# A gated attention and expert kernel: the last normed rows' stores waited for at the first gather, the search begun with the ones alone

**Profiler page.** The page is one execution under the profiler, slowest core; times in us unless marked ns, Lnnn a source line. Parts: engine busy times, 40 slices in busy tenths (PEclk is TensorE's granted clock), DMA queues, the critical chain, the costliest instruction groups (busy, mean ns, idle before and its releaser), DMA issues.

```text
span 1847.9 us, 28897 instructions
## 1 busy us (share of the span) xinstructions
PE 1711.2 (93%) x10635; PEld 868.1 (47%) x10636; DVE 1298.7 (70%) x2157; ACT 1144.0 (62%) x1744; POOL 768.9 (42%) x681
## 2 busy tenths in 40 slices
PE   7778888888578999999999999999999999999998
PEld 4345555544463444444444444444444444444443
DVE  5788888745578776768667776776777677675660
ACT  2377667766126874775686477568647746874650
POOL 2166666664222442444344243434424443452312
PEclk8579999988799999999999999999999999999999
DMA  4344444334323634654362464446246444524103
GB/s 165 72 114 127 127 127 127 104 139 150 104 70 96 217 115 114 171 154 114 92 195 84 117 171 152 114 104 198 75 117 179 149 103 114 189 64 115 45 1 46
DMA packets 126101, 223.18 MB, mean 121 GB/s; under 512 B 16602, under 2 KB 62042, under 8 KB 125966
## 3 DMA queue, kind: packets, MB, share of 16 engines
q1 hardware_dynamic: 111630, 187.82, 33.0%
q0 software_dynamic: 14336, 33.56, 9.4%
HBM read 174.00 MB, written 33.55 MB: 112 GB/s over the span
## 4 chain that ended last, share of the span: by engine, by line
PE 66%; DVE 4%; ACT 2%; issue 1%; POOL 1%; DMA 0%; POOLq 0%; ACTq 0%; DVEq 0%
PE p_results L2445 12%; PE p_results L2447 12%; PE p_results L2446 12%; PE p_products L2427 10%; PE p_products L2430 10%; PE p_products L2429 10%; PE p_tokens_T L2407 1%; ACT hidden_hi L1818 1%; ACT hidden L1818 1%; ACT weights_scanned L128 0%; PE p_tokens_T L2366 0%; DVE carried L2010 0%; PE p_tokens_T L2391 0%; ACT down_weights_hi L1793 0%; DVE onehot_p L2093 0%
## 5 line engine op out<-in xcount | busy, mean ns | idle before, releaser
L2445 PE MATMUL p_results<-down_weights_hi,hidden_hi 128*128 128x512 f16 x1024 | 388.1, 379 | 1.0 <-DVE hidden_lo L2157 1.0
L2447 PE MATMUL p_results<-down_weights_hi,hidden_lo 128*128 128x512 f16 x1024 | 388.1, 379 | 0.0
L2446 PE MATMUL p_results<-down_weights_lo,hidden_hi 128*128 128x512 f16 x1024 | 388.1, 379 | 0.0
L1818 ACT ACTIVATE hidden_hi<-hidden,b_scaled,relu_scale 128x512 f16<-128x512 f32 x256 | 206.5, 807 | 254.0 <-DVE hidden L2134 194.5
L2427 PE MATMUL p_products<-token_blocks_hi,up_blocks_hi 128*128 128x512 f16 x896 | 340.2, 380 | 11.3 <-DVE token_blocks_lo L2223 4.2
L2430 PE MATMUL p_products<-token_blocks_hi,up_blocks_lo 128*128 128x512 f16 x896 | 340.1, 380 | 0.0
L2429 PE MATMUL p_products<-token_blocks_lo,up_blocks_hi 128*128 128x512 f16 x896 | 340.1, 380 | 0.0
L2157 DVE TENSOR_TENSOR hidden_lo<-hidden,hidden_hi 128x512 f16<-128x512 f32 x256 | 211.4, 826 | 92.2 <-ACT hidden L1818 91.8
L480 POOL TENSOR_TENSOR probs<-exps,probs 128x512 f16<-128x512 f32 x160 | 188.7, 1183 | 120.5 <-ACT probs L528 118.9
L1693 POOL DMA_INDIRECT out_rows<-results,index_scatter x64 | 114.3, 1787 | 228.5 <-ACT results L1849 182.8
L1818 ACT ACTIVATE hidden<-hidden,b_scaled,relu_scale 128x512 f32<-128x512 f32 x256 | 204.7, 799 | 0.0
(11 more groups left out here) (383 smaller groups left out, 3231.9 us busy)
## 6 DMA issues: line engine op xcount, KB each, us to landing
weights_raw<-in_w SPq DMA_DIRECT2D x128, 512.0 KB, 5.1
weights_scanned<-in_w SPq DMA_DIRECT2D x118, 512.0 KB, 4.3
x_in<-in_x SPq DMA_DIRECT2D x8, 1024.0 KB, 5.2
x_rows<-in_x SPq DMA_DIRECT2D x8, 1024.0 KB, 6.5
q_stack<-q_hi SPq DMA_DIRECT2D x64, 128.0 KB, 2.9
out_rows<-x_rows SPq DMA_DIRECT2D x8, 1024.0 KB, 4.4
normed_rows<-x_normed SPq DMA_DIRECT2D x7, 1024.0 KB, 4.6
q_stack<-q_lo SPq DMA_DIRECT2D x32, 128.0 KB, 3.0
```

The source lines that it names most:

```text
L1818: done = act.activation(rows_of, hid[:, k, :], ACT.Relu, scale=relu_scale[:, bass.ds(e, 1)], bias=b1s[:, bass.ds(e * FC + chunk, 1)])
L2445: pe.matmul(py[:, t, :], high[:, tok], w2h[:, at, :], start=begin, stop=False)
L2446: pe.matmul(py[:, t, :], high[:, tok], w2l[:, at, :], start=False, stop=False)
L2447: done = pe.matmul(py[:, t, :], low[:, tok], w2h[:, at, :], start=False, stop=end)
```

**Timings so far.**

- median of three runs: 1850.02 us
- the profiled execution: 1849.63 us
- its span, first to last instruction: 1847.9 us
- PE, DVE, ACT, POOL busy: 93%, 70%, 62%, 42% of the span
- mean granted TensorE clock: 0.964 of full

**Reference program.**

```python
x = x + tanh(g_xattn) * cross_attention(layernorm(x), ctx)      # 16 heads, 154 context rows
xf = layernorm(x)                                               # 4096 rows, "normed rows"
scores = softmax(xf @ router_w + router_b)                      # 4096 x 8 experts
G, idx = top_k(scores.T, 1024)                                  # each expert takes its 1024 best rows
h1 = relu(xf[idx] @ w1 + b1)                                    # 512 -> 2048, per expert
eo = h1 @ w2 + b2                                               # 2048 -> 512
x = x + tanh(g_ffn) * zeros.at[idx].add(eo * G)
```

**Patch.** The store semaphore `s_xn2st` moves into `keep`, and the wait for it moves from SP's end in the first block to POOL, just ahead of the first gather. `x_in` and `x_normed2` become the two halves of `tokens_T`, which moves into `keep` as well. In the second block POOL raises `w_lo` and `expert_added` first, makes `ones` alone, and raises the new `ones_ready`; PE begins the search on that. DVE no longer waits at its start. The transpose of b1 is put behind PE's count of round 1, into the PSUM tile `py`, and DVE's reduction of b1 into round 2, ahead of scale step 0. The waits for `consts_ready` stand now on PE ahead of the powers of round 4 and on DVE behind the search. The idle products take `ones` on both sides.

```diff
--- before.py
+++ after.py
@@ -145,10 +145,9 @@
         logits = sb("router_logits", [P, NT, E])
         lmax, lsum = sb("logit_max", [P, NT]), sb("exp_sum", [P, NT])
         id16 = sb("identity_half", [P, P], F16)
-        xin = sb("x_in", [P, TT, D])
+        xin, xn2 = keep["tokens"][:, 0], keep["tokens"][:, 1]
         xn = sb("x_normed", [P, TT, D])
         xr = sb("x_rows", [P, 2, TT, D])
-        xn2 = sb("x_normed2", [P, TT, D])
         val = sb("values", [P, TT, D])
         qh = sb("q_hi", [P, 2, DC, TB], F16)
         ql = sb("q_lo", [P, DC, TB], F16)
@@ -222,7 +221,7 @@
         s_xin = sem("x_loaded")
         s_xr = [sem(f"x_rows_loaded{k}") for k in range(2)]
         s_x1st = [sem(f"x1_stored{k}") for k in range(2)]
-        s_xn2st = sem("xn2_stored")
+        s_xn2st = keep["s_xn2st"]
         s_keys, s_qs, s_m = [sem(f"keys_stacked{b}") for b in range(B)], sem("queries_stacked"), sem("maxima_stacked")
         pool_order, dve_order = sem("pool_order"), sem("dve_order")
         consts_ready, id16_ready, ctx_pad_ready = sem("consts_ready"), sem("identity_half_ready"), sem("ctx_pad_ready")
@@ -435,7 +434,6 @@
                 sp.dma_start(rows(xn2_d, LAST)[:, t, :], xn2[:, t, :]).then_inc(s_xn2st, 16)
             for k in range(2):
                 sp.wait_ge(s_x1st[k], 16 * (BLKS // 2))
-            sp.wait_ge(s_xn2st, 16 * (LAST + TT))
 
         @block.gpsimd
         def _(pool):
@@ -1381,7 +1379,7 @@
         raw = sb("weights_raw", [P, RING, 2 * D])
         xh = sb("token_blocks_hi", [P, BLOCKS7, 2, TB], F16)
         xl = sb("token_blocks_lo", [P, BLOCKS7, 2, TB], F16)
-        xf = sb("tokens_T", [P, BLOCKS, DC, TB])
+        xf = keep["tokens"]
         first = sb("first_product", [P, TB])
         both = sb("first_and_sixth", [P, TB])
         three = sb("first_sixth_fifth", [P, TB])
@@ -1461,7 +1459,7 @@
         s_scat = [sem(f"scattered{k}") for k in range(TT)]
         pool_order, dve_order = sem("pool_order2"), sem("dve_order2")
         consts_ready, b1_full, b1_done, tanh_done = sem("consts_ready2"), sem("b1_full"), sem("b1_done"), sem("tanh_done2")
-        scores_ready, parts_ready = sem("scores_ready"), sem("parts_ready")
+        scores_ready, parts_ready, ones_ready = sem("scores_ready"), sem("parts_ready"), sem("ones_ready")
         mask_ready, counted = sem("mask_ready"), sem("counted")
         w_hi, w_lo = sem("weights_hi_done"), sem("weights_lo_done")
         w_parts, w_sums = sem("weight_sums_part"), sem("weight_sums_ready")
@@ -1659,7 +1657,11 @@
         def _(pool):
             order = Order(pool, pool_order)
 
+            pool.sem_inc(w_lo, RING)
+            pool.sem_inc(expert_added, 1)
             order.mark(pool.memset(ones[:, :], 1.0))
+            order.settled()
+            pool.sem_inc(ones_ready, 1)
             order.mark(pool.memset(ones_f[:, :], 1.0))
             order.mark(pool.memset(before[:, :], 1.0))
             order.mark(pool.memset(seg, 1.0))
@@ -1677,8 +1679,6 @@
             order.mark(pool.tensor_copy(iota_j[:, :], posi.rearrange("p e t -> p (e t)")[:, 0:SLOTS]))
             order.settled()
             pool.sem_inc(consts_ready, 1)
-            pool.sem_inc(w_lo, RING)
-            pool.sem_inc(expert_added, 1)
 
             def gather(e, q):
 
@@ -1766,6 +1766,7 @@
                     order.settled()
             pool.sem_inc(parts_ready, 1)
             pool.wait_ge(idx_ready, 1)
+            pool.wait_ge(keep["s_xn2st"], 16 * (NT // TT - 1 + TT))
             for q in range(TILES):
 
                 pool.indirect_dma_start((gath, yb)[q // TT][:, q % TT, :], None, xn2_d[:, :],
@@ -1894,7 +1895,7 @@
             act.wait_ge(s_small, 32)
             act.activation(tg[:, :], gate[:, :], ACT.Tanh).then_inc(tanh_done, 1)
             act.wait_ge(b1_full, 1)
-            act.activation(b1t[:, :], pt[:, 0:E * FC], ACT.Copy).then_inc(b1_done, 1)
+            act.activation(b1t[:, :], py[:, 0, 0:E * FC], ACT.Copy).then_inc(b1_done, 1)
             for k in range(2):
                 act.wait_ge(s_scan[k], 16 * 3)
                 scan_weights(act, keep, 2 * SCANS - 2 + k, scan[:, k, :])
@@ -1986,12 +1987,7 @@
                     dve.sem_inc(scl_ready, 1)
 
 
-            dve.wait_ge(consts_ready, 1)
             dve.sem_inc(scores_ready, 1)
-
-            dve.wait_ge(b1_done, 1)
-            link(dve.tensor_reduce(btop[:, :], b1t[:, :].rearrange("p (e c) -> p e c", c=FC), AX.X, ALU.max,
-                                   apply_absolute_value=True))
             halves_of = scores.bitcast(U16).rearrange("p e (t z) -> p t e z", z=2)
             for k in range(TRIES):
                 order.mark(dve.memset(places_of[:, k, :], float(k + 1)))
@@ -2012,6 +2008,10 @@
                             key[:, part, :].unsqueeze(1).broadcast_to([P, TRIES, NT // HALVES, E]),
                             cand.unsqueeze(2).broadcast_to([P, TRIES, NT // HALVES, E]),
                             ALU.is_ge).then_inc(mask_ready, 1)
+                    if done + n == 2:
+                        dve.wait_ge(b1_done, 1)
+                        link(dve.tensor_reduce(btop[:, :], b1t[:, :].rearrange("p (e c) -> p e c", c=FC), AX.X, ALU.max,
+                                               apply_absolute_value=True))
                     for step in islice(scale_steps, {2: 1, 3: 3, 4: 2, 5: 2, 6: 2}.get(done + n, 0)):
                         scale_step(0, step)
                     for weights, part in islice(first_low, int(done + n >= ROUNDS - 2)):
@@ -2057,6 +2057,7 @@
                 link(dve.tensor_tensor(incl, incl, total, ALU.subtract))
                 link(dve.tensor_tensor(place, incl, within, ALU.add))
 
+            dve.wait_ge(consts_ready, 1)
             link(dve.tensor_reduce(cnt[:, :], totals[:, 0], AX.X, ALU.add))
             link(dve.tensor_scalar(cnt[:, :], cnt[:, :], -1.0, float(TOPK), ALU.mult, ALU.add))
             places(totals[:, 1])
@@ -2331,9 +2332,6 @@
 
         @block.tensor
         def _(pe):
-            pe.wait_ge(s_small, 32)
-            pe.transpose(pt[:, 0:E * FC], b1_rows, ident[:, :]).then_inc(b1_full, 1)
-            pe.wait_ge(b1_done, 1)
             flat_mask = mask.rearrange("p m e t -> p (m e t)")
 
             def scale_T(e):
@@ -2356,9 +2354,9 @@
             def idle_products(count):
 
                 for _ in range(count):
-                    pe.matmul(py[:, TT - 1, 0:P], ones[:, :], before[:, :], start=True, stop=True)
-
-            pe.wait_ge(consts_ready, 1)
+                    pe.matmul(py[:, TT - 1, 0:P], ones[:, :], ones[:, :], start=True, stop=True)
+
+            pe.wait_ge(ones_ready, 1)
             for n in range(ROUNDS):
                 for h in range(HALVES):
                     pe.wait_ge(mask_ready, n * HALVES + h + 1)
@@ -2367,9 +2365,13 @@
                                          try_mask[:, :, t:t + SUMS, :].rearrange("p m t e -> p m (t e)"),
                                          start=t == 0, stop=t == NT - SUMS)
                 done.then_inc(counted, 1)
+                if n == 1:
+                    pe.wait_ge(s_small, 32)
+                    pe.transpose(py[:, 0, 0:E * FC], b1_rows, ident[:, :]).then_inc(b1_full, 1)
                 if n == 2:
                     scale_T(0)
                 if n == 4:
+                    pe.wait_ge(consts_ready, 1)
                     scale_all(0)
                 idle_products(16)
             idle_products(12)
@@ -2500,6 +2502,8 @@
                 "scores": ctx.enter_context(nc.sbuf_tensor("router_scores", [P, E, NT], F32)),
                 "scan": ctx.enter_context(nc.sbuf_tensor("weights_scanned", [P, 2, SCAN], F32)),
                 "wmax": ctx.enter_context(nc.sbuf_tensor("weights_max_parts", [P, 2, SCANS], F32)),
+                "tokens": ctx.enter_context(nc.sbuf_tensor("tokens_T", [P, BLOCKS, DC, TB], F32)),
+                "s_xn2st": ctx.enter_context(nc.semaphore("xn2_stored")),
                 "s_scan": [ctx.enter_context(nc.semaphore(f"scan_in{k}")) for k in range(2)],
                 "scan_free": ctx.enter_context(nc.semaphore("scan_free"))}
         io["xn2_d"] = nc.dram_tensor("normed_rows", [B * S, D], F32).ap()
```

**Predicted.** The path was taken as barrier, constants, search, gather, then PE-bound expert products, with the change shortening the first two. 8.2 - 1.6 - 0.3 = 6.3 us less gave 1843.7 from a median of 1850.02, range 1840.0 to 1848.5.

**Effect.** The kernel needs nearly the same time, 0.27% less.

The changed kernel takes 1844.86 us, the median of 20 runs (1841.51 to 1849.73), against 1849.72 for the kernel before in 20 runs. The ratio is 0.9973 with a 95% interval of 0.9964 to 0.9981, that is 3.5 to 6.7 us less. The profiled execution has a span of 1841.7 us, 6.2 less than before.

A forecast was written before the change was run, and what follows sets the result against it.

The forecast's parts named there:

- Barrier: End of block one: without SP's store wait the barrier opens on DVE's drain, a gain of 3.7 us.
- Rival B: End of block one: the barrier still waits for the stores; gain 4.3 us, time 1845.7, chance 0.12.
- Search begun early: Start of the search: DVE's first memset 8.1 us earlier, 3.7 from the barrier, 4.4 from constants and b1's reduction.
- What is late next: Round 2: small loads land at 471.9, ACT's scans follow, DVE waits some 1.6 us; gain there 8.2.
- POOL's constants: Rounds 0 and 1: POOL's constants stretch DVE by 1.4 us, hidden by its 1.6 us wait in round 2.
- The rule I weighed: Rounds 0 and 1: by the skill page, casts hold DVE full length, some 2.4 us; gain would be 5.5.
- POOL beside the search: Rounds 3 to 6: POOL's weight sums and score parts stretch DVE there, costing 1.6 us; gain 6.6.
- The rise may slip to round 3: Search: PE's clock rises later, 16 slow idle products end some 0.6 us late at worst; 0.3 taken.
- At nothing: First gather and search: the moved store wait, later constants waits, idle products on ones and shared memory cost nothing.
- Sum: Whole kernel: 8.2 - 1.6 - 0.3 = 6.3 us gained, giving a median of 1843.7.
- Rival A: Round 2: small loads come early, constants stretch little, search isn't held; gain 8.1 us, time 1841.9, chance 0.17.
- Rival C: Search and lists: PE stays at half clock, slower than before, about 1858 if it lasts; chance 0.05.

The follow-up runs named there:

- e1: The kernel before with only the store wait moved to the first gather and the memory shared, search still behind all constants and b1: 1846.02 us.
- e2: The changed kernel with SP's wait for the stores put back at the end of block one: 1847.92 us.
- e5: The changed kernel with POOL's first weight sums and score parts held until PE has counted round 14: 1843.45 us.
- e4: The kernel before with only x_in and x_normed2 laid into the memory of the transposed tokens and the semaphore kept: 1849.46 us.
- e3: The changed kernel with ACT's last two scans ahead of its tanh and its copy of b1: 1843.89 us.
- e7: The changed kernel with the split of the scores on DVE in rounds 8 to 12 instead of POOL, ACT's order kept: 1843.60 us.
- e6: The changed kernel with ACT's scans ahead of tanh and b1, and the scores split on DVE in rounds 8 to 12 instead of POOL: 1843.02 us.

**Why the prediction was right, and where it was not.**

The forecast was 1843.7 in a range of 1840.0 to 1848.5, most likely less than 0.5% from no change; measured were 1844.86 and 0.27%. The mechanism was right in its main parts: the barrier, the early start, the hold of round 2 by ACT's scans, and POOL's work paid for behind it. Two of its steps failed, what starts the chain in round 2 and what hides POOL's constants. By its own steps:

- **Barrier.** 3.7 us foretold, 3.68 shown by e1's key copy. Rival B falls: SP's drain took 7 ns with four stores in flight.
- **Search begun early.** First memset 8.1 us earlier; shown 7.96 by the key copy from the scores' start.
- **What is late next.** I said that the small loads would land at 471.9, 5.1 behind the scores' start, and hold round 2 until 8.4. Round 2 was held until 8.80, by the chain of b1 copy and scans that I named. But the start of that chain was wrong: "PE goes on it" at the landing failed. The loads were there at 4.27 and PE transposed at 5.49, because in its order the transpose stands behind round 1's count. e2 shows that the landing has slack. I had written that order down myself and not asked when round 1 would be done. That 8.4 and 8.80 lie so close is luck: the loads came 0.9 earlier than I took, and the transpose 1.2 behind them.
- **POOL's constants.** "The 1.6 us that DVE waits in round 2 hide that" failed for the same reason. Round 1 took 5.73 - 2.94 = 2.79 in place of 2.03, with the mask pair at 469.11 stretched to 1.14 from 0.63 beside a cast, and the wait itself began only after that count, so the 0.76 stood on the path. About 0.5 of it is POOL's; in e1, where POOL stretches no instruction of round 1, that round still took 2.27, with PE's count at the low clock. So the term that I put at 1.4, all of it hidden, measured about 0.5, none of it hidden, and the gain at round 2 was 16.61 - 8.80 = 7.81 for my 8.2.
- **The rule I weighed.** The Trainium skill, page "SBUF — State Buffer", section "Who interferes with whom", says that a DVE instruction with two SBUF inputs contends with a GpSimd instruction that reads SBUF. The instruction that I held against it, the tensor_scalar at 486.13 in the earlier trace rows, reads one tile, so it can't test that sentence; and I read its length wrongly. It was stretched by only 0.29 because the cast beside it had begun 0.47 earlier:

```profile
485.66 0.90 POOL L1762 CAST parts<-results 128x256 bf16<-128x256 f32 x1
```

The cast ended at 486.56, the tensor_scalar at 486.60. After the change three more end so: the one at 477.49 ends at 477.96, POOL's subtraction beside it at 477.93; that at 479.16 at 479.88, POOL's at 479.85; that at 480.25 at 480.84, the cast beside it at 480.82. With two inputs the trace is mixed: the scalar_tensor_tensor at 474.67 took 0.47 and ended at 475.14, POOL's sum beside it at 475.10, but the one at 478.23 ended at 478.57, 0.31 ahead of the cast that began before it. So the full length that I took from that page doesn't hold for two inputs beside a cast here. The sum by that rule, 5.5, is closer to the measured 5.82 than mine, but by luck: it took 2.4 us from the casts where about 0.5 was measured, and let round 2 hide 1.6 where it hid nothing.
- **POOL beside the search.** 1.6 us given back behind round 2, and 0.3 by the clock: 1.9 in all; from round 2 to round 14 it is 27.43 before and 29.42 after, 1.99. The size is right. e5 shows 1.95 of it to be POOL's doing, the slow clock included, which came through POOL too: with the sums and parts away, the clock doesn't fall before the stop between rounds 6 and 7. "The rise may slip to round 3" was not how the clock cost: it had risen by 472 and fell again behind 480.5 (0.64 from there to 485.0), in rounds 5 and 6, and there is a second low stretch at 488, where the kernel before has one slow set in all behind its first rise. A clock at half beyond round 4 was one of my own signs of being wrong, and it came.
- **At nothing.** The store wait at the gather cost nothing: the last store had landed by 462.1 + 7.1 = 469.2, and the first gather starts at 522.66. Nor did the shared memory (e4).
- **Sum.** 6.3 foretold, 5.82 in the joint. Rival A, the full 8.1, falls with the hold. Rival C came in part: the chain has two slow sets and a half-slow one where one was, but the low clock doesn't last.
- **The shift isn't the same to the end.** I had listed that as a sign of error. At the second gather it is 5.82, and 1.3 of it is gone by the end, most of it some 20 us behind that gather, by the clock of 0.50 for 0.73. From the second gather to the end the profiles take 1315.3 (e4) to 1317.1 (e3). e1 with the PE order of before has 1316.8, and e7 with the new one has 1315.7. So it is not the new order of the search that decides; what does decide how long the clock stays low behind that stop remains open.

**What to carry to other kernels.**

When a wait is taken from the head of a chain, follow each moved instruction to the one ahead of it in its own engine's queue: the transpose was late through the count before it, not through its load, and the whole chain behind it hung there. A helper engine's work that is "off the path" is paid for by whatever runs beside it: find the stretched instructions, add them up, and move the work into waits of the engine that would be held (e6), not merely later (e5). Where the first stage of a kernel varies by several us from run to run, compare stages within the trace.

**What the runs showed of the hardware that was not expected.**

In e3 a DVE tensor_scalar on 1x3 numbers took 0.76 us in place of 0.16 and ended at 476.63, with a POOL cast of 128x256 that ended at 476.62: not its own size set its time, but the end of the POOL instruction. This doesn't hold for every DVE instruction, as the one at 478.23 above was done 0.31 us before its cast. And less work on PE can cost more time there: in e3 PE was busy 0.48 of the 2 us behind 476, the clock granted at 478 to 480 was 0.50, and the next 16 idle products took 1.89 us in place of 1.06.
